# Attention probabilities turned on VectorE instead of TensorE, with attention, norms and the last layer reordered

**Profile.** One profiled execution on the slowest core, in us unless ns is written; L12 is line 12 of the kernel. 1 busy time (PEld: TensorE's weight loads), 2 busy tenths in 40 slices (PEclk: granted clock), 3 DMA queues, 4 the chain that ended last, 5 costly groups with the idle time before them and its releaser, 6 DMA issues.

```text
span 782.8 us, 10918 instructions
## 1 busy us (share of the span) xinstructions
PE 770.3 (98%) x3998; PEld 659.0 (84%) x3998; DVE 483.6 (62%) x1139; ACT 399.0 (51%) x632; POOL 104.9 (13%) x134
## 2 busy tenths in 40 slices
PE   8999999999999999999999999999999999999996
PEld 7887888888888888888888888888888888888885
DVE  4887368933788338873388634895358943685114
ACT  5674834547355562556536364364734538344331
POOL 4735010200112001110002101020010200101001
PEclk9999999999999999999999999999999999999998
DMA  9820000100002000020010100001000100000000
GB/s 345 334 81 0 1 28 28 55 27 1 28 28 81 0 0 27 27 80 0 15 38 27 54 0 27 27 29 51 0 27 27 54 27 0 0 0 28 0 1 28
DMA packets 18295, 31.94 MB, mean 41 GB/s; under 512 B 2016, under 2 KB 13920, under 8 KB 16864
## 3 DMA queue, kind: packets, MB, share of 16 engines
q1 hardware_dynamic: 17424, 30.83, 11.0%
q10 hardware_dynamic: 848, 0.80, 0.3%
HBM read 27.41 MB, written 4.22 MB: 40 GB/s over the span
## 4 chain that ended last, share of the span: by engine, by line
PE 94%; DVE 3%; ACT 1%; issue 1%; DMA 0%; POOL 0%; POOLq 0%; DVEq 0%; ACTq 0%
PE main L1142 57%; PE main L1111 13%; PE side L1030 4%; PE side L1032 4%; PE side L1159 4%; PE side L1031 4%; PE main L1159 4%; PE side L1084 1%; PE main L1330 1%; ACT hid_new L512 1%; PE side L1330 1%; PE side L1252 0%; PE side L1287 0%; DMA x_tok<-in_x 0%; DVE hid_lo L647 0%
## 5 line engine op out<-in xcount | busy, mean ns | idle before, releaser
L1142 PE MATMUL main<-hid_hi,w 128*128 128x512 f32 x1024 | 400.3, 391 | 0.0
L1142 PE MATMUL main<-hid_lo,w 128*128 128x512 f32 x1024 | 399.1, 390 | 0.0
L647 DVE TENSOR_TENSOR hid_lo<-hid_new,hid_hi 128x512 fp32r<-128x512 f32 x128 | 97.6, 764 | 235.5 <-ACT hid_hi L486 235.3
L1142 PEld LDWEIGHTS main<-hid_lo,w 128*128 128x128 f32 x1024 | 192.4, 188 | 39.2
L1142 PEld LDWEIGHTS main<-hid_hi,w 128*128 128x128 f32 x1024 | 192.4, 188 | 38.6
L486 ACT ACTIVATE hid_new<-main,scales 128x512 f32<-128x512 f32 x128 | 88.2, 689 | 243.5 <-PE main L1142 241.8
L486 ACT ACTIVATE hid_hi<-main,scales 128x512 fp32r<-128x512 f32 x128 | 87.2, 682 | 0.0
L1111 PE MATMUL main<-fT_lo,w 128*128 128x512 f32 x224 | 87.2, 389 | 0.0
L1111 PE MATMUL main<-fT_hi,w 128*128 128x512 f32 x224 | 87.2, 389 | 0.0
L459 ACT ACTIVATE gated<-main,scales 128x512 f32<-128x512 f32 x56 | 38.6, 690 | 47.5 <-PE main L1111 47.5
L368 POOL TENSOR_TENSOR att_rstd<-att_var_eps,neg_half 128x2 f32<-128x2 f32 x16 | 11.1, 693 | 346.2 <-DVE att_var_eps L797 346.2
(11 more groups left out here) (158 smaller groups left out, 1073.7 us busy)
## 6 DMA issues: line engine op xcount, KB each, us to landing
w_raw<-in_h SPq DMA_DIRECT2D x8, 1024.0 KB, 19.6
n_tok<-in_x SPq DMA_DIRECT2D x7, 512.0 KB, 3.8
x_feat<-in_xT SPq DMA_DIRECT2D x7, 512.0 KB, 3.7
x_rows<-rows_kept SPq DMA_DIRECT2D x7, 512.0 KB, 3.6
x_tok<-in_x SPq DMA_DIRECT2D x7, 512.0 KB, 3.8
out<-y_tok SPq DMA_DIRECT2D x7, 512.0 KB, 2.9
w_raw<-in_w SPq DMA_DIRECT2D x3, 1024.0 KB, 10.6
x_tok<-in_x SPq DMA_DIRECT2D x1, 256.0 KB, 3.1
```

Source lines behind the costliest of these rows:

```text
L647: ins = dve.tensor_tensor(dst, src, hi.bitcast(fp32), ALU.subtract)
L1142: last = pe.matmul(main[o % 4][:, :], w_tile(f"h{n}", k, o * P, P), x, start=start, stop=stop)
```

**Starting point.**

| what | value |
|---|---|
| time, median of 3 runs | 785.13 us (784.88 to 785.24) |
| the profiled execution | 784.81 us, span 782.8 us |
| busy: PE, DVE, ACT, POOL | 770.3, 483.6, 399.0, 104.9 us |
| share of the span: PE, DVE, ACT, POOL | 98%, 62%, 51%, 13% |
| chain that ended last | PE 94%, DVE 3%, ACT 1%, issue 1% |
| PE: transposes of the probabilities, L1084 | 70, mean 272 ns each |
| one chunk in the loop, 236.61 to 331.15 us | PE busy 94.54, DVE 60.30, ACT 48.95 us |
| end, 767.38 to 783.00 us | PE busy 7.67, DVE 8.07, POOL 2.37 us |
| granted clock of PE | 0.997 |

**Reference program.**

```python
def attn(x, qk, ov):
    scores = einsum('bsd,de,bte->bst', x, qk, x) / SCALE
    scores = where(tril, scores, -inf)
    return einsum('bst,btd,de->bse', softmax(scores), x, ov)

def ffn(x, ...):                       # tlin(x, w, s) = (x @ w.T) * s, w in {-1, 0, 1}
    h = silu(tlin(x, w1_w, w1_s)) * tlin(x, w2_w, w2_s)
    h = gelu(tlin(h, h1_w, h1_s))
    h = gelu(tlin(h, h2_w, h2_s))
    return tlin(h, w3_w, w3_s)

x = x + layernorm(attn(layernorm(x)))
x = x + layernorm(ffn(layernorm(x)))
```

**Patch.** The probabilities of chunk a, two token tiles (3 blocks of 128x128) and then two more (7 blocks), are turned by VectorE's 32x32 transposes into the SBUF tile `turned`, in two rounds of 16 instructions. High and low parts are then taken from `turned` and not from PSUM. Queries, values, scores and the first attention products stand two hidden tiles earlier, the last two attention products one tile earlier. The features and rows of x for chunk 1 have buffers of their own, the statistics of x are taken earlier in the gated layer, and the norm of the output is applied after the low parts of x. The third flag's sum goes to another bank and is asked for before the second hidden layer, and no longer before the queries. In the last chunk the last layer finishes token tile 0 before it goes on with tile 1, and then does tiles 2 and 3.

```diff
-    TRI = [7 * P, 2 * P, 4 * P, 0]
+    TRI = [0, P, 4 * P, 0]
+    x_feat1 = place_first("x_feat1", DT * S)
+    x_rows1 = place_first("x_rows1", 2 * S)
-        flag_psum = [main[0], side[3], side[3]]
+        flag_psum = [main[0], side[3], main[1]]
 # GpSimd
                 for o in range(4, HT):
+                    if o == HT - 1:
+                        roots("x", 1)
                     first_parts(o)
-                    roots("out", f)
+                    root("out", f, 0)
                     if b is not None:
                         roots("x", b)
+                    root("out", f, 1)
 # ScalarE
                 if j == 3:
-                    act.wait_ge(pT_psum, TT * a + 2)
+                    act.wait_ge(p_turned, 2 * a - 1)
             def probs_high(a, j):
-                if j == 3:
+                if j == 0:
+                    act.wait_ge(scores_psum, TT * a + TT)
+                if j == 2:
                     act.wait_ge(att_psum, 2 * a + 1)
-                high(pT_hi[:, TRI[j]:TRI[j] + w], side[(j + 2) % 4][:, 0:w], pT_psum,
-                     TT * a + j + 1, pT_hi_set)
+                some = slice(TRI[j], TRI[j] + (j + 1) * P)
+                high(pT_hi[:, some], turned[:, some], p_turned, 2 * a - 1 + j // 2, pT_hi_set)
 # VectorE
+            def turn_probs(a, h, *bands):
+                if h == 0 and bands[0] == 0:
+                    dve.wait_ge(out_stored, 16 * a)
+                if h == 1 and bands[0] == 0:
+                    dve.wait_ge(pT_lo_set, TT * a - TT + 2)
+                dve.wait_ge(probs_set, TT * a + 2 * h + 2)
+                n = (3, 7)[h]
+                dst = turned[:, 0:n * P].rearrange("p (t b m) -> p t b m", t=n, b=4)
+                for b in bands:
+                    rows = probs[32 * b:32 * b + 32, 0:n * P].rearrange("p (t c m) -> p t c m",
+                                                                        t=n, c=4)
+                    for c in range(4):
+                        last = dve.transpose(dst[32 * c:32 * c + 32, :, b, :], rows[:, :, c, :])
+                if bands[-1] == 3:
+                    last.then_inc(p_turned, 1)
...
                     first_gated_half(1, o)
+                    if o in (1, 2):
+                        x_stats(1, o - 1)
...
                 norm_feat(f, a)
-                if not second:
-                    h(1, 1)
+                h(1, 0)
                 for k in range(DT):
                     low(col(xT_lo, k), ...)
+                if not second:
+                    apply_out(f - 1)
+                h(1, 1)
+                flag_sums(0)
+                h(1, 2)
...
+                h(1, 4)
                 row_maxima(a, 0)
                 row_maxima(a, 1)
-                h(1, 7)
+                turn_probs(a, 0, 0, 1, 2, 3)
+                h(1, 5)
                 row_maxima(a, 2)
                 row_maxima(a, 3)
-                h(2, 0)
                 probs_low(f, 0)
                 probs_low(f, 1)
-                h(2, 1)
+                turn_probs(a, 1, 0, 1)
+                h(1, 6)
+                turn_probs(a, 1, 2)
+                h(1, 7)
+                turn_probs(a, 1, 3)
                 probs_low(f, 2)
-                h(2, 2)
                 probs_low(f, 3)
...
-                    if o == 2:
-                        norm_out_stats(f, 1)
-                    if o in (4, 5) and b is not None:
-                        x_stats(b, o - 4)
+                    if o in (0, 1) and b is not None:
+                        x_stats(b, o)
+                    if o == 3:
+                        norm_out_stats(f, 1)
 # TensorE
             def queries(f):
-                    pe.wait_ge(low_flag_set, 3)
             def to_scores(f, a, full):
-                for o in range(HEAD, 4):
-                    hidden(f, 1, o, full)
-                if isinstance(f, int) and f == 0:
-                    sum_low_sums(2)
+                queries(f)
+                hidden(f, 1, 3, full)
+                values()
                 hidden(f, 1, 4, full)
-                queries(f)
-                hidden(f, 1, 5, full)
-                values()
-                hidden(f, 1, 6, full)
                 scores(f, 0)
                 scores(f, 1)
-                hidden(f, 1, 7, full)
+                hidden(f, 1, 5, full)
                 scores(f, 2)
                 scores(f, 3)
+                hidden(f, 1, 6, full)
+                if isinstance(f, int) and f == 0:
+                    pe.wait_ge(hi_set[1], 6)
+                    sum_low_sums(2)
+                attend(f, 0)
+                attend(f, 1)
+                hidden(f, 1, 7, full)
             def from_probs(f, a, full):
-                hidden(f, 2, 0, full)
-                probs_transposed(a, 0)
-                probs_transposed(a, 1)
-                hidden(f, 2, 1, full)
-                probs_transposed(a, 2)
-                attend(f, 0)
-                attend(f, 1)
-                hidden(f, 2, 2, full)
-                probs_transposed(a, 3)
-                hidden(f, 2, 3, full)
+                for o in range(3):
+                    hidden(f, 2, o, full)
                 attend(f, 2)
                 attend(f, 3)
+                hidden(f, 2, 3, full)
 # last_chunk
-                last_layers(f, full)
+                last_layer(f, 0, full, range(HT - 1))
+                last_layer(f, 1, full, range(3))
+                last_layer(f, 0, full, range(HT - 1, HT))
+                last_layer(f, 1, full, range(3, HT))
+                last_layer(f, 2, full)
+                last_layer(f, 3, full)
```

More of the change, by code:

```diff
@@ L166, in two, with feat_of, rows_of @@
         return bank[:, :].rearrange("p (k s) -> p k s", k=2)
+    def feat_of(a):
+        return x_feat1 if isinstance(a, int) and a == 1 else x_feat
+    def rows_of(a):
+        return x_rows1 if isinstance(a, int) and a == 1 else x_rows
     def count_before(some, n):
@@ L211, in sandwich_kernel @@
             sem("scores_psum"), sem("masked"), sem("max_set"), sem("probs_set"))
-        pT_psum, pT_hi_set, pT_lo_set = sem("pT_psum"), sem("pT_hi_set"), sem("pT_lo_set")
+        pT0_psum, p_turned = sem("pT0_psum"), sem("p_turned")
+        pT_hi_set, pT_lo_set = sem("pT_hi_set"), sem("pT_lo_set")
         att_psum = sem("att_psum")
@@ L288, in load_feat @@
             def load_feat(a):
-                sp.dma_start(x_feat[:, :].rearrange("p (k s) -> p k s", k=DT),
+                sp.dma_start(feat_of(a)[:, :].rearrange("p (k s) -> p k s", k=DT),
                              xT_in[a, :, :].rearrange("(k p) s -> p k s", p=P)).then_inc(feat_loaded, 16)
@@ L297, in spread_rows @@
                 sp.wait_ge(rows_written, 16 * a)
-                sp.dma_start(x_rows[:, :], rows_kept.partition_broadcast(P)).then_inc(rows_loaded, 16)
+                sp.dma_start(rows_of(a)[:, :], rows_kept.partition_broadcast(P)).then_inc(rows_loaded, 16)
             def load_piece(n, done):
@@ L308, in _ @@
                 load_piece(n, piece_loaded[n])
+            load_feat(1)
             low_any = sp.alloc_register("sp_low_any")
@@ L325, in _ @@
                 raw_weights(1, FLAG_PIECES[1])
-            sp.wait_ge(hi0_set[1], HT)
-            sp.wait_ge(lo0_set[1], HT)
-            load_feat(1)
             spread_rows(1)
@@ L422, in body @@
                     if isinstance(f, int) and f == 0:
-                        roots("x", a)
                         pool.wait_ge(xT_lo_set, DT)
@@ L499, in probs_high @@
             def probs_high(a, j):
-                if j == 3:
+                if j == 0:
+                    act.wait_ge(scores_psum, TT * a + TT)
+                if j == 2:
                     act.wait_ge(att_psum, 2 * a + 1)
-                w = (j + 1) * P
-                high(pT_hi[:, TRI[j]:TRI[j] + w], side[(j + 2) % 4][:, 0:w], pT_psum,
-                     TT * a + j + 1, pT_hi_set)
+                some = slice(TRI[j], TRI[j] + (j + 1) * P)
+                high(pT_hi[:, some], turned[:, some], p_turned, 2 * a - 1 + j // 2, pT_hi_set)
             def sum_low(s):
@@ L511, in sum_low @@
                     act.wait_ge(act_summed, count_before(ACT_SUMS, s))
-                act.activation(hid_new[:, 0:cols // 2].bitcast(bf16), low_halves(s), ACT.Copy,
+                spare = turned if piece in FLAG_PIECES[2] else hid_new
+                act.activation(spare[:, 0:cols // 2].bitcast(bf16), low_halves(s), ACT.Copy,
                                accum_out=low_sum[:, s:s + 1]).then_inc(act_summed, 1)
@@ L556, in first @@
                 softmax_first(2)
-                copy(pT0[:, TRI0[2]:TRI0[2] + 3 * P], pT0_bank[2][:, 0:3 * P], pT_psum, 3, pT0_set[2])
+                copy(pT0[:, TRI0[2]:TRI0[2] + 3 * P], pT0_bank[2][:, 0:3 * P], pT0_psum, 3, pT0_set[2])
                 copy(v0[:, 3 * D:4 * D], side[1][:, 0:D], v0_psum, 3, v0_set[2])
@@ L560, in first @@
                 first_sum_eps(1)
```

(163 more changed lines are left out.)

**After the run.** Faster: a run takes 1.2% less time than it did.

The changed kernel takes 776.03 us (775.76 to 776.3, four runs) against 785.05 us for the kernel before in the same runs: ratio 0.9883, 95% interval 0.9867 to 0.9899, or 9.0 us less. The profiled execution took 775.98 us, its span 773.9 us for 782.8 before.

What follows compares the result with a forecast made beforehand. TensorE, busy 98% of the span, was taken to bound the kernel, so only what it executes or waits for counts. Sum: 785.1 - 7.5 + 1.0 - 0.3 - 2.7 = 775.6 us, range 773.4 to 778.8.

Steps and rivals of the forecast that it cites:

- Transposes off TensorE: Each of seven chunks: ten transposes of the probabilities leave TensorE, 1.07 us a chunk, 7.5 us gained in all.
- The wait behind the turning: First attention products: TensorE may wait 0 to 0.5 us a chunk for VectorE; 0.15 taken, 1.0 us lost in all.
- The estimate of the first round: VectorE's first turning round: sixteen 32x96 transposes take some 4.5 us, about 0.18 us fixed each, until 276.0.
- The start: First layer: the 1.55 us last-flag wait goes, busy VectorE and early queries give most back; 0.3 us gain stays.
- the queries would come before their rows: Start: queries, moved sooner, may come before their rows, giving back part of the 1.55 us flag wait.
- The end: Last chunk: VectorE begins its output tiles near 770.1 instead of 772.76, the last at 775.3; 2.7 us less.
- The way to slower: VectorE turning: 32x96 transpose costs 0.447 us, first round 7.2, attention waits 3.2 a chunk, about 797 us; slower 0.04.

**Why the prediction was right, and where its terms were off.**

The kernel took 776.03 us for a forecast of 775.6 us (773.4 to 778.8), 9.0 us less than before. The main cause is that ten 128x128 transposes a chunk left TensorE, the engine that is busy 98% of the span. With the turning given back to TensorE and every other part of the change kept, the kernel took 782.37 us, 6.3 us more, and a chunk in the loop took 94.6 us, for 93.8 us with the change and 94.5 us before it. The reordered last layer is the second cause: with its old order alone put back the kernel took 778.5 us, 2.5 us more.

The main mechanism was forecast rightly. That the sum came within 0.5 us was partly luck, as its terms were off by up to 1.0 us each, to both sides. Term by term:

1. *Transposes off TensorE, forecast 7.5 us.* Right in mechanism, a little small: 8.2 us. Over six chunks the kernel with the transposes on TensorE takes 7.04 us more than one without them and without the wait behind the turning, 1.17 us a chunk, and the first chunk 1.14 us more. The forecast had 1.07 us, from a gap that leaves out the slower restart of the tile behind it (the tile of 16 matmuls behind the first group of transposes takes 3.66 us, and 3.64 us where the transposes are on VectorE). The price to read is the distance between starts, 0.11 us, and not the row's duration. The Trainium skill, "TensorE: Matmul & The Clock Gate", Part 4, gives about 275 ns as the duration of a 128x128 transpose in a kernel's context. The float32 transposes of this trace have 272 ns, near it, but ten of them held the engine for 1.1 us and not 2.7, as they overlap.

2. *The wait behind the turning, forecast 0.15 us a chunk, 0 to 0.5 possible, 1.0 us in all.* This term was off the most: the wait cost 0.33 us in each of six chunks, 2.0 us. The estimate of the first round, sixteen 32x96 transposes in 4.5 us, was met (4.52 us, 0.28 us from start to start, with the 0.18 us fixed for each that it assumed: 0.447 us for 256 columns and 0.28 for 96 give the same). The low parts of the probabilities were put at 279.1 against a demand at 278.6, half a microsecond late, and the sum then took 0.15 us without a reason from rows. Measured, the first of them was ready 2.7 us behind the turning, not 3.1, and TensorE began with it before the second was done; the first attention product stands 0.22 us behind the end of its tile, and the one behind it 0.1 us more. With the two products moved one tile later the kernel took 774.29 us, 1.7 us less. The list of waits shows up to 0.5 us for the weight load at this place, more than the engine lost.

3. *Not forecast:* a wait of about 0.1 us in the gated layer of most chunks, for VectorE's reading of the last output tiles (that layer takes 14.62 to 14.69 us, 14.53 before). It stays with the turning on TensorE, where six chunks take 567.68 us for 567.29 before, so it belongs to the new order, which costs 0.4 us net in the loop. Which part of the order makes it was not tried.

4. *The start, forecast 0.3 us of gain* from a wait of 1.55 us for the third flag, less what earlier statistics and queries two hidden tiles sooner give back. It was 0.8 us, without the transposes of the first chunk. The stretch before layer 1 of the first chunk is 1.05 us longer, as VectorE is late by the statistics of x for the next chunk: with these statistics back behind the gated layer, layer 1 begins at 44.76 us and not at 45.65. (The other three kernels with early statistics begin it at 45.98 to 46.24, so this loss is 1.1 to 1.6 us.) The first chunk itself is 3.03 us shorter, of which 1.14 are transposes and 1.55 the flag wait; 0.3 stays unexplained. The forecast feared that the queries would come before their rows. They do not: the low parts of x are ready near 55.5 us and TensorE asks at 56.56. The early statistics are what makes them ready: with the statistics late and the queries still early the kernel took 783.38 us. In the kernel before, statistics and queries were both late, and the queries waited for the flag and not for their rows. So the early statistics pay for the early queries; the flag's new place alone, in the old order, was not tried.

5. *The end, forecast 2.7 us.* VectorE's queue begins 2.6 us sooner, counted from the last layer's first matmul (5.54 to 2.91 us), as forecast. The stretch gained 2.2 us, since the last two stores took 2.1 us instead of 1.7. The kernel with the old order had 1.7 again, and 15.4 us for this stretch, as before; why a store takes longer was not tried.

The sum of what the traces show: -8.2 (transposes) + 2.0 (the wait behind the turning) + 0.4 (the new order in the loop) - 0.8 (start) - 2.2 (end) = -8.8 us, where the spans differ by 8.9; the rest is rounding. The forecast was a gain of 9.5 us. It had the transposes 0.7 us and the start 0.5 us too small, the wait 1.0 us too small, nothing for the 0.4 us, and the end 0.5 us too large, and these errors cancelled in the main.

The way to slower, that a narrow VectorE transpose costs as much as a wide one, did not come about: from start to start it is 0.28 us for 96 columns, 0.41 for 224 and 0.45 for 256. The Trainium skill, "VectorE: DVE Perf Modes", Rules for kernel authors, advises TensorE for a 128x128 transpose when PSUM will do as its destination. Here the measurement decides otherwise: VectorE pays 75.3 us of its own time in all for 8.2 us of TensorE's, and the kernel gains because VectorE had that time free (it was busy 62% of the span before, and 71% after).

**What to carry to other kernels.**

Where one engine is busy 98% of the span, work moved off it pays its start-to-start time in full, even at nine times the price (75.3 us for 8.2) on an engine that idles, as long as the result is there when it is asked for. Put the consumer one unit of work behind the point where the chain is just ready: here that alone was worth 1.7 us. Do not read that worth from the chain's shares: VectorE held 8% of the chain, and taking it out of the chain gave 2.0 us of 774. When early work makes an engine late, look at what it enables before moving it back: with the queries moved sooner, the early statistics cost 1 us and saved some 8; whether both could have stayed late at no loss was not tried.

**What the runs showed of the hardware.**

With the statistics late, TensorE idled 5.7 us once, which put the next matmul 5.8 us back, and the matmuls behind it ran at 1.2 GHz (granted clock 0.50 from 62 to 66 us, starts 0.427 us apart for 512 columns) before they returned to 2.4 GHz (0.227 us, as ahead of the wait, where the granted clock was 1.00 from 44 to 55 us). The wait thus cost 8.6 us (5.8 + 2.8), half as much again as its length. The Trainium skill, "TensorE: Matmul & The Clock Gate", Part 1, puts idle TensorE at 1.2 GHz and gives N / 1.2 GHz between cold matmuls, 426.7 ns for 512 columns; the trace agrees, with 427 ns. The flag wait of 1.55 us in the kernel before had no such sequel: its queries start 0.30 us apart once and 0.23 to 0.24 us from the second on.
